# Graph attention and a mixture of experts in one kernel: the fine weights one step later, the shift directly behind the statistics, four pairs' second norms one step later

### What does this kernel compute?

```python
def _L0_gnn_ref(inp, adj, W1, W2, W3):
    h1, h2, h3 = (einsum('bnc,cd->bnd', inp, W) for W in (W1, W2, W3))
    e = leaky_relu(einsum('bnd,bmd->bnm', h1, h2), 0.2)
    e = where(adj[None] > 0, e, -1e12)
    return relu(einsum('bnm,bmd->bnd', softmax(e), h3))

def _L0_ffn_ref(x, router_w, w1, w2, w3):        # E = 8 experts, H = 341, top 2
    probs = softmax(flat @ router_w.T)
    topk_probs, topk_idx = top_k(probs, 2)       # then normalised to sum 1
    h = silu(einsum('nc,ehc->neh', flat, w1)) * einsum('nc,ehc->neh', flat, w3)
    y = einsum('neh,ech->nec', h, w2)
    return einsum('ne,nec->nc', gates, y)

x = x + _L0_gnn_ref(_layernorm(x), adj, L0_gnn_W1, L0_gnn_W2, L0_gnn_W3)
x = x + _L0_ffn_ref(_layernorm(x), L0_ffn_router_w, L0_ffn_w1, L0_ffn_w2, L0_ffn_w3)
```

### What does the change do?

`STEP_OF`, the step in which a block's second norm is applied, grows by one for the blocks of pairs below block `LATER = 10`, which are pairs 2-3, 4-5, 6-7 and 8-9. Their routing and their scatters follow, as both are derived from `STEP_OF`. Pair 10-11 keeps its steps 13 and 14, so step 13 now applies the norms of blocks 9 and 10. On VectorE `second_shift` (a reciprocal square root by Newton steps) moves from behind the row sums and first statistics to directly behind the residual and its moments. The fine part of the weights of expert e is computed and stored in step e + 3 instead of e + 2; the coarse part stays in step e + 2.

```diff
--- before.py
+++ after.py
@@ -27,7 +27,9 @@
 SR = 4
 
 
-STEP_OF = {b: blocks[-1] + 2 + (blocks.index(b) if r < NG - 3 else 0) for r, blocks in enumerate(GROUPS) for b in blocks}
+LATER = NB - 6
+STEP_OF = {b: blocks[-1] + 2 + (blocks.index(b) if r < NG - 3 else 0) + (len(blocks) == 2 and b < LATER)
+           for r, blocks in enumerate(GROUPS) for b in blocks}
 STEPS = NB + 4
 SECOND_OF = [[b for b in range(NB) if STEP_OF[b] == i] for i in range(STEPS)]
 
@@ -212,7 +214,7 @@
                          fill[:]).then_inc(null_filled, 16)
             sp.dma_start(out[T:T + BT, :].rearrange("(p g) c -> p g c", g=TI), fill[:, :, 0:C]).then_inc(rest_zeroed, 16)
             for i in range(NB + 2):
-                e = i - SPLIT_FROM
+                e = i - SPLIT_FROM - 1
                 if 0 <= e < E:
                     sp.wait_ge(w_lo_set, e + 1)
                     sp.dma_start(split_w[e].bitcast(fp32), w_split[e % 2][:].rearrange("p s k -> p (s k)").bitcast(fp32)).then_inc(w_stored[e % 2], 16)
@@ -658,6 +660,8 @@
                     route(r)
                 if 0 <= i - 2 < NB:
                     residual(i - 2)
+                    if i - 2 == GROUPS[GROUP_OF[i - 2]][-1]:
+                        second_shift(GROUP_OF[i - 2])
                 if 0 <= b < NB:
                     dve.wait_ge(probs_set, b + 1)
                     wait(dve, att_set, b)
@@ -667,14 +671,12 @@
                     if step == i:
                         for c in FIRST_NORMS[k]:
                             first_moments(c)
-                if 0 <= i - 2 < NB and i - 2 == GROUPS[GROUP_OF[i - 2]][-1]:
-                    second_shift(GROUP_OF[i - 2])
                 for r in ROUTE_OF[i]:
                     route_on(r)
                 for k, step in NORM_STEP.items():
                     if step + 1 == i:
                         first_shift(k)
-                e = i - SPLIT_FROM
+                e = i - SPLIT_FROM - 1
                 if 0 <= e < E:
                     dve.wait_ge(w_hi_set, e + 1)
                     DVE.tensor_tensor(w_split[e % 2][:, 1, :], w_raw[e % 2][:], w_split[e % 2][:, 0, :].bitcast(fp32),
```

### Where does the old version spend its time?

How to read it: one execution, slowest core, us unless ns; L and a number is a source line. 1 busy time by engine, 2 the same in 40 slices (tenths; PEclk the granted TensorE clock), 3 DMA queues, 4 the chain that set the end, 5 groups by cost and what they waited for, 6 DMA issues and landing times.

```text
span 662.0 us, 8200 instructions
## 1 busy us (share of the span) xinstructions
PE 460.1 (70%) x2123; PEld 349.7 (53%) x2123; DVE 416.7 (63%) x1243; ACT 314.4 (47%) x653; POOL 390.5 (59%) x315
## 2 busy tenths in 40 slices
PE   4566657575768642103988899999989998997930
PEld 3455546363556531102666576766666676775720
DVE  4857755857778768710766576767767666773730
ACT  3455457465765723001544455555545554553520
POOL 4310540172765747771077787878778787687855
PEclk9766667666777755555999999999999999998975
DMA  8503536342221212236367787968879797787623
GB/s 213 153 18 108 194 102 190 112 173 103 81 72 58 69 41 64 101 135 244 121 171 194 197 200 196 214 177 203 197 210 207 192 202 193 185 185 204 107 25 27
DMA packets 59598, 96.62 MB, mean 146 GB/s; under 512 B 7072, under 2 KB 44320, under 8 KB 53536
## 3 DMA queue, kind: packets, MB, share of 16 engines
q1 hardware_dynamic: 32992, 77.34, 35.4%
q0 software_dynamic: 26560, 18.76, 19.5%
HBM read 61.75 MB, written 34.33 MB: 145 GB/s over the span
## 4 chain that ended last, share of the span: by engine, by line
POOL 31%; issue 18%; DMA 14%; DVE 14%; PE 11%; ACT 11%; SPq 1%; POOLq 0%; ACTq 0%; DVEq 0%
POOL out_dram L829 23%; DMA out_dram<-y_row,xt 12%; POOL sorted_rows L804 7%; ACT xn L416 3%; ACT rows L403 3%; PE ps L270 2%; DVE stats L535 2%; PE ps L271 1%; PE ps L272 1%; PE ps L311 1%; ACT w L472 1%; DVE low L650 1%; ACT att L458 1%; ACT rows L409 1%; PE ps L314 1%
## 5 line engine op out<-in xcount | busy, mean ns | idle before, releaser
L829 POOL DMA_INDIRECT out_dram<-y_row,xt x156 | 248.9, 1595 | 108.2 <-issue 45.2
L804 POOL DMA_INDIRECT sorted_rows<-rows,where x128 | 126.0, 985 | 134.5 <-DVEq L629 97.6
L496 ACT ACTIVATE act<-ps 128x512 f32<-128x512 f32 (+1 forms) x117 | 69.8, 596 | 156.3 <-PE ps L272 156.3
L742 DVE TENSOR_TENSOR hid<-ps,act 128x512 f32<-128x512 f32 (+1 forms) x117 | 80.7, 690 | 99.9 <-PE ps L272 99.6
L270 PE MATMUL ps<-x_hi,w 128*128 128x512 f32 (+1 forms) x234 | 99.7, 426 | 1.8 <-DMA w<-split_w 1.8
L272 PE MATMUL ps<-x_hi,w 128*128 128x512 f32 (+1 forms) x234 | 93.1, 398 | 0.0
L271 PE MATMUL ps<-x_lo,w 128*128 128x512 f32 (+1 forms) x234 | 92.8, 396 | 0.0
L724 DVE TENSOR_TENSOR hid_lo<-hid,hid_hi 128x512 fp32r<-128x512 f32 (+1 forms) x117 | 80.3, 687 | 9.3 <-ACT hid_hi L483 9.3
L483 ACT ACTIVATE hid_hi<-hid 128x512 fp32r<-128x512 f32 (+1 forms) x117 | 72.7, 623 | 0.0
L270 PE MATMUL ps<-hid_hi,w 128*128 128x512 f32 (+1 forms) x117 | 49.6, 424 | 21.4 <-ACT y_sb L488 21.4
L346 PE MATMUL ps<-ident,xt 128*128 128x128 f32 x156 | 24.8, 283 | 45.2 <-DMA xt<-sorted_rows 45.2
(11 more groups left out here) (142 smaller groups left out, 795.3 us busy)
## 6 DMA issues: line engine op xcount, KB each, us to landing
w<-split_w SPq DMA_DIRECT2D x39, 1066.0 KB, 6.0
xt<-sorted_rows SPq DMA_DIRECT2D x39, 260.0 KB, 2.9
split_w<-w SPq DMA_DIRECT2D x8, 1066.0 KB, 5.0
w_raw<-weights_dram SPq DMA_DIRECT2D x8, 533.0 KB, 6.1
x_in<-x_dram SPq DMA_DIRECT2D x16, 256.0 KB, 5.4
out_dram<-x_in SPq DMA_DIRECT2D x16, 256.0 KB, 4.4
out_dram<-y_row,xt POOLq DMA_INDIRECT x156, 4.7
sorted_rows<-fill SPq DMA_DIRECT2D x9, 260.0 KB, 2.8
```

The costliest lines, as they stand in the source:

```text
L496: SCA.activation(act[j % 2][0:m, :], h1_ps[j % 2][0:m, :], ACT.Silu).then_inc(act_set, 1)
L742: DVE.tensor_tensor(hid[j % 3][0:m, :], h3_ps[j % 2][0:m, :], act[j % 2][0:m, :], ALU.mult).then_inc(hid_set, 1)
L804: POOL.indirect_dma_start(out=sorted_rows, out_offset=bass.IndirectOffsetOnAxis(ap=where[k][r % SR][:, c:c + 1], axis=0), in_=rows[k][:, b ...
L829: POOL.indirect_dma_start(out=out, out_offset=bass.IndirectOffsetOnAxis(ap=xt[i % XR][:, g, C:C + 1].bitcast(i32), axis=0), in_=y_row[i % ...
```

### How fast was the old version?

| | |
|---|---|
| time before, median of 3 runs | 663.21 us (661.94 to 664.76) |
| profiled execution: time, span | 663.8 us, 662.0 us |
| TensorE busy | 460.1 us (70%) |
| VectorE busy | 416.7 us (63%) |
| ScalarE busy | 314.4 us (47%) |
| GpSimd busy | 390.5 us (59%) |
| chain that ended last | POOL 31%, issue 18%, DMA 14%, DVE 14%, PE 11%, ACT 11% |
| scatters, GpSimd L804, x128 | 126.0 us busy, 134.5 us idle before them, 97.6 of it for the places (L629) |

### Did it help?

New time over old: 0.975, so faster.

The changed kernel takes 646.85 us, the median of four runs (645.34 to 648.37), against 663.48 us beside it. The ratio is 0.975, with a 95% interval of 0.9717 to 0.9783. The span of the profiled execution went from 662.0 to 646.6 us.

The account below looks back on a forecast made before the run. The prediction took the first stage to be held by each step's wait for the fine copy and four pairs' wait for the shift, then by GpSimd's scatters. Its sum was 663 - 18 + 7 = 652 us, range 644 to 661.

Parts of the forecast that it names:

- 18 us gained in the loop of the first stage: First-stage loop: the eight steps with weights go from 125.6 to about 107 us, so 18 us come off.
- 7 us given back in the scatters: End of first stage, GpSimd: pair 8 and 9's 20 us of scatters overrun a step of about 13 by 7 us.
- main mechanism: First-stage loop: the next scores no longer wait for the fine copy on VectorE (1.27 us) in every step.
- the later norms taken as a gain without a price in the loop: First-stage loop: second norms of four pairs a step later remove their wait for the shift; no loop cost counted.
- The wait for the shift: First-stage loop, step 5: the second norm waits for the shift, 3.0 us from seed to shift; removed from four pairs.
- The way to a slower kernel: First-stage loop: later store delays the next weight load, holding ScalarE every step; with 7 us scatter backlog 668 us; slower 0.07.

### Why the time came out as it did

The change took the kernel from 663.5 to 646.9 us. The forecast was 652 us: 18 us gained in the loop of the first stage and 7 us given back in the scatters. Its direction and its main mechanism held. Three of its steps did not: the size of the loop's gain, the later norms taken as a gain without a price in the loop, and the cause of the loss in the scatters.

**The main cause is the fine weights.** In the kernel before, VectorE stood idle for 37.0 us in eight steps: its copy of the fine part of the weights waited for ScalarE's coarse part, which comes at the very end of ScalarE's step, and the next block's scores stood behind that copy in VectorE's order. With the fine copy one step later the coarse one is long done; VectorE has no such wait and computes the scores while ScalarE is at its norms. Moving only the fine copy and its store took the kernel from 663.0 to 638.2 us, 24.8 us off. Undoing only this in the changed kernel gave 660.6 us. The forecast named this wait, and it holds.

VectorE kept to its program order: in step 5 of the kernel before, the products for the scores were there at 87.48 us, but `low`, the first operation of the scores, did not start until 98.14 us, directly behind the copy at 96.84 us, for which VectorE had sat idle for 6.55 us. This agrees with the Trainium skill, "PSUM — Partial Sum Buffer", section "Engine vs sequencer instructions", which says that the queues of ScalarE, VectorE and GpSimdE are strictly first in, first out.

**The loop's gain was sized too small.** The forecast took the eight steps with weights from 125.6 to 107 us, from the pace of the later steps, 12.3 us, plus the 1 us of the coarse copy. They took 102.2 us, 12.8 a step, so 23.4 us came off where 18 were forecast. The coarse copy is 1.1 us, but it starts while TensorE transposes the block just normed, and hides there in part: 0.8 us or less of it showed in the chain of the steps. Another 5.3 us came off ahead of step 2, where the shift of the second norm no longer stands behind 16 first statistics (3.2 us); that was not in the sum. It is worth less than it looks: with the shift put back, step 2's norm began 4.7 us later, but step 5 was level with the changed kernel.

**The wait for the shift was taken for a gain of the later norms, and beside the moved fine copy it was none.** The forecast listed the wait of four pairs' second norms for their shift (3.0 us from its first operation to its last) as a second thing that the change removes, and gave the later norms no price in the loop. That is the step of the forecast that failed. With the four pairs' norms in their old steps, and the other two parts kept, the eight steps took 102.7 us against 102.2 with the norms later: no saving. The whole kernel took 636.1 us without the later norms and 646.9 with them, so they cost 10.8 us. The wait was real in the kernel before, and the two savings do not add up: with the fine copy put back beside the coarse one, the later norms and the earlier shift still brought the eight steps from 125.6 to 115.1 us, but the fine copy moved alone brought them to 100.7.

**What they cost was not priced: a step with two norms, and a routing in the wrong step.** When four pairs move and pair 10-11 stays, step 13 applies the norms of blocks 9 and 10. It took 18.1 us, against 11.5 with one norm. ScalarE does a second norm (1.65 us) and two more copies, and waits 1.04 us for that norm's shift and 2.39 us for its transposes through the single bank. Wherever the doubled step was put, it was the long one: 17.1 us for step 7 with one delayed pair (641.2 us), 17.1 us for step 11 with three (642.1 us). The second cost comes from the routing, which moves one step later with its pair. Pair 8-9 is then placed right ahead of step 15's scores and shift, and ScalarE's norms of that step wait 3.23 us for the shift. The scatters of pair 10-11 begin 24.3 us behind the start of step 14's first norm, against 20.4 us with three delayed pairs. Of the 4.7 us between those two runs this accounts for 3.8 us, as that norm starts at the same time in both (198.4 and 198.5 us). With three pairs the same wait, 3.45 us, falls in step 13; without later norms neither step has it. This second cost is read from the traces; no run isolates it.

**The scatters hardly overran.** The forecast gave back 7 us, since pair 8-9 would hold GpSimd for 20 us in a step of 13. The pair's 16 scatters took from 201.6 to 222.5 us. VectorE ended the places of pair 10-11 at 222.2 us (its last reduction of `where` starts at 221.98 and takes 0.22), so the overrun was 0.3 us. Between the two placings lay 21 us, not 13; step 15, in between, applies the norms of blocks 12 and 13 together, before and after the change. The queue ran on without a gap, and its last scatter started 16.7 us earlier, 283.45 against 300.12 us. That is as much as the whole gain, 16.6 us; the second stage took 362 us before and 363 us after.

**The sum came near by misses that offset each other, and that is luck.** At step 14's first norm the kernel was 20.6 us ahead where 18 were forecast: the steps with weights and those ahead of them gave 28.8 us, and 8.2 us were lost in steps 11 to 14. Another 4.1 us were lost from there to the scatters of pair 10-11, where 7 were forecast for another cause. These scatters began at 239.3 us before and 222.8 us after, 16.5 us ahead, and the unbroken queue behind them is as long in both, 61 us.

**The way to a slower kernel did not occur.** It was that the later store would delay the next weight load, and hold ScalarE in every step, for 668 us; that figure was given without its terms. The waits of ScalarE in the loop after the change have no line for a weight load; weight loads landed in 6.3 us where they had taken 6.1.

**The shift's place is worth 2 us or so, with a sign that seems to depend on the norms.** With the norms later, putting the shift back made the kernel 2.5 us faster (644.4 against 646.9 us); with the norms in their old steps, the early shift made it 2.1 us faster (636.1 against 638.2 us). A norm that uses the shift in the same step wants it early, while a norm of the next step doesn't, and there the shift only delays the row sums. That reading fits both numbers, but no run isolates it, and the differences are small: the 95% intervals of the two ratios overlap in either comparison (0.9717 to 0.9783 and 0.969 to 0.9755; 0.9568 to 0.9632 and 0.9602 to 0.9679).

### What carries over to other kernels?

In a software pipeline with ordered engines, look for an instruction that waits for something computed at the very end of another engine's step: whatever stands behind it pays the wait, so the price is in the stalled successors and not in its own 1.3 us, and moving it one step later takes it away. Before delaying a stage by a step for some of the blocks only, write down which blocks each step then serves: where delayed and undelayed blocks meet, one step has twice the work and may serialize on a single buffer. Write down also what each delayed piece of work now stands ahead of. Test the parts of a combined change one by one; here the whole gained 16.6 us while the moved fine copy alone gained 24.8.

### What did the runs show of the hardware?

The granted clock of TensorE was higher where it was fed more closely. In the eight steps with weights it was busy 83.1 of 125.6 us (66%) at a mean clock of 0.66 before, and 73.1 of 102.2 us (72%) at 0.74 after; while only scatters remained it was 0.50, the lower level of 1.2 GHz. So part of the shorter steps may be a quicker TensorE; that the closed gaps raised its clock is read from these rows, and no run tried it by itself. The two stretches before, and the scatter stretch after:

```profile
44.32:169.94 125.62, 83.11 (x367) 64.85 (x366) 83.06 (x304) 72.67 (x167) 37.90 (x39) 0.66 0.41 135
169.94:219.01 49.07, 36.76 (x190) 29.34 (x191) 37.15 (x144) 33.30 (x84) 31.69 (x33) 0.76 0.22 66
```

```profile
222.00:285.00 63.00, 9.58 (x42) 7.72 (x42) 36.35 (x165) 8.68 (x22) 47.79 (x49) 0.50 0.30 93
```

The direction agrees with the Trainium skill, "TensorE: Matmul & The Clock Gate", section "What's actually happening", by which the throttled state is the default and activity releases it.
